# Values of two heads instead of four in the first stage of a fused layer-norm, attention and sign-network kernel

**Profiler page.** One profiled execution on the slowest core, in us unless ns is written; L12 is line 12 of the kernel. 1 busy time (PEld: TensorE's weight loads), 2 busy tenths in 40 slices (PEclk: granted clock), 3 DMA queues, 4 the chain that ended last, 5 costly groups with the idle time before them and its releaser, 6 DMA issues.

```text
span 4051.7 us, 65464 instructions; the slowest of 8 cores (4032.3 to 4051.7 us)
## 1 busy us (share of the span) xinstructions
PE 3955.3 (98%) x20224; PEld 1924.4 (47%) x20224; DVE 2875.0 (71%) x3115; ACT 2711.6 (67%) x2875; POOL 1431.3 (35%) x1042
## 2 busy tenths in 40 slices
PE   6899999999999999999999999999999999999999
PEld 3444444555555555555555555555554423444444
DVE  6547877777677777767777776777776788666666
ACT  4459888787787878777887887888788894000000
POOL 0015444333243333424333332434331112455544
PEclk9899999999999999999999999999999999999999
DMA  7864454444444444444444444444443175888774
GB/s 258 213 210 157 157 172 155 136 152 150 150 140 145 142 147 145 149 147 141 146 142 147 146 149 146 141 145 142 146 134 117 70 160 125 202 207 196 172 182 130
DMA packets 417865, 629.26 MB, mean 155 GB/s; under 512 B 234368, under 2 KB 300928, under 8 KB 403072
## 3 DMA queue, kind: packets, MB, share of 16 engines
q1 hardware_dynamic: 403712, 557.95, 46.2%
q10 hardware_dynamic: 13824, 67.12, 5.5%
HBM read 477.15 MB, written 92.27 MB: 141 GB/s over the span
## 4 chain that ended last, share of the span: by engine, by line
PE 91%; DVE 3%; ACT 3%; issue 2%; DMA 1%; DVEq 0%; ACTq 0%; SPq 0%
PE pj L729 21%; PE psA L822 20%; PE avb L840 20%; PE psA L917 11%; PE pj L742 8%; PE pj L898 3%; PE psA L707 2%; ACT pT L1342 2%; PE avb L898 1%; PE mc L898 1%; PE mc L683 1%; DVE rec L1111 1%; DMA xr<-x 1%; PE psA L664 1%; PE mc L849 1%
## 5 line engine op out<-in xcount | busy, mean ns | idle before, releaser
L1342 ACT ACTIVATE pT<-psA,negc 128x1024 bf16<-128x1024 f32 x2048 | 2248.9, 1113 | 507.3 <-PE psA L822 495.0
L822 PE MATMUL psA<-kv 128*128 128x512 bf16 x4096 | 1219.3, 379 | 23.4 <-ACT pT L1342 21.2
L840 PE MATMUL avb<-pT,kv 128*128 128x512 bf16 x4096 | 1199.4, 379 | 0.4 <-ACT pT L1342 0.4
L729 PE MATMUL pj<-xc,WT 128*128 128x512 bf16 x4096 | 1113.3, 380 | 1.5 <-ACT xc L1270 1.5
L575 POOL TENSOR_TENSOR sq<-kv 128x512 bf16<-128x512 bf16 x256 | 285.4, 1115 | 2069.8 <-ACT kv L1257 900.6
L822 PEld LDWEIGHTS psA<-kv 128*128 128x128 bf16 x4096 | 385.6, 98 | 534.6 <-issue 110.2
L729 PEld LDWEIGHTS pj<-xc,WT 128*128 128x128 bf16 x4096 | 400.8, 98 | 485.9 <-issue 5.9
L1099 DVE TENSOR_TENSOR acc<-acc,tmp 128x2048 bf16<-128x2048 bf16 x384 | 591.2, 1540 | 41.4 <-DVE tmp L1096 1.9
L840 PEld LDWEIGHTS avb<-pT,kv 128*128 128x128 bf16 x4096 | 399.2, 98 | 360.1 <-issue 10.0
L1111 DVE RECIPROCAL rec<-mc 128x512 f32<-128x512 f32 x128 | 429.8, 3358 | 179.8 <-PE mc L849 179.6
L1096 DVE TENSOR_TENSOR tmp<-pT 128x2048 bf16<-128x2048 bf16 x384 | 537.2, 1399 | 28.2 <-ACT pT L1342 25.8
(11 more groups left out here) (111 smaller groups left out, 2874.9 us busy)
## 6 DMA issues: line engine op xcount, KB each, us to landing
xc<-s_xn SPq DMA_DIRECT2D x120, 2048.0 KB, 8.8
xr<-x ACTq DMA_DIRECT2D x32, 1024.0 KB, 6.7
xp<-x SPq DMA_DIRECT2D x128, 256.0 KB, 4.9
xq<-x SPq DMA_DIRECT2D x64, 512.0 KB, 5.4
oc<-s_o SPq DMA_DIRECT2D x16, 2048.0 KB, 13.0
out<-xq ACTq DMA_DIRECT2D x64, 512.0 KB, 6.6
wst<-wq SPq DMA_DIRECT2D x16, 1024.0 KB, 6.0
s_xn<-xc SPq DMA_DIRECT2D x32, 512.0 KB, 4.8
```

What stands on the lines that cost most here:

```text
L729: ins = pe.matmul(pj[G % 2].ap(), WT[MAT[kind]][hw % 2][:, ic * 128:(ic + 1) * 128], xv[:, :, ic, :], start=(ic == 0), stop=(ic == NIC - 1 ...
L822: ins = pe.matmul(psA[U % 2][:, j * 512:(j + 1) * 512], kT[h % 2][:, kt * 128:(kt + 1) * 128], qT[h % 2][:, qc * 512:(qc + 1) * 512], star ...
L840: ins = pe.matmul(avb.ap(), V[(h // 2) % 2][:, kt * 256 + (h % 2) * 128:kt * 256 + (h % 2) * 128 + 128], pT[(U // 4) % 3][:, (U % 4) * 102 ...
L1342: act.activation(pT[q % 3][:, (U % 4) * 1024:(U % 4 + 1) * 1024], psA[U % 2].ap(), AF.Exp, bias=negc[h % 2][:, 2:3]).then_inc(S("exd"), 1)
```

**Starting point.**

| what | value |
|---|---|
| timed executions, two | 4345.56 and 4806.82 us, median 4576.19 us |
| the profiled execution's own time | 4053.22 us |
| its span, slowest core (eight: 4032.3 to 4051.7) | 4051.7 us |
| PE busy | 3955.3 us (98%) |
| DVE busy | 2875.0 us (71%) |
| ACT busy | 2711.6 us (67%) |
| POOL busy | 1431.3 us (35%) |
| chain that ended last, by engine | PE 91%, DVE 3%, ACT 3%, issue 2%, DMA 1% |
| mean granted TensorE clock of the cores | 0.994 to 0.997 |

**Computes.**

```python
xn = layernorm(x)                                    # x: (8, 4096, 2048)
def lora_linear(x, W, b, Bm, Am):
    return x @ W.T + b + 0.5 * (x @ Bm.T) @ Am.T     # rank 16
q, k, v = (split16(lora_linear(xn, ...)) for each)   # 16 heads of 128
attn = softmax(q @ k.T * 128 ** -0.5)
att = lora_linear(merge(attn @ v), Wo, bo, Bo, Ao)
a = sign(layernorm(xn) * gamma + beta)
ffn = (a @ sign(weight - mean(weight, axis=1)).T + bias) * alpha
out = x + att + ffn
```

**Change tried.** The first stage computes the values of heads 0 and 1 only. The value blocks 2 and 3 come later in the list of blocks, and their values are projected in the loop during heads 0 and 1 (`has_v`). All eight blocks of the first stage are turned by TensorE, and the two transposing DMAs there go. The order of turnings, merges and weight loads follows.

```diff
-    blocks = [("v", 0), ("v", 1), ("v", 2), ("v", 3), ("q", 0), ("k", 0), ("q", 1), ("k", 1)]
+    blocks = [("v", 0), ("v", 1), ("q", 0), ("k", 0), ("v", 2), ("v", 3), ("q", 1), ("k", 1)]
...
-    NTW = 6
+    NTW = 8
...
-            return (0, 5, 7, 8)[i] if i < 4 else i + 6
-        return i + 1 if i < 4 else 3 * i - 6
+            return (0, 3, 5, 6, 8, 9, 10, 12, 14, 15, 16, 18)[i] if i < 12 else i + 8
+        return (1, 2, 4, 7, 11, 13, 17, 19)[i]
...
     def has_v(QC):
-        return 2 <= QC // NQC <= 13
+        return QC // NQC <= 13
...
             for t in range(NT):
                 store_xn(t)
-                if t in (2, 3):
-                    sp.wait_ge(S("mAe"), 4 * (t + 2) + 4)
-                    load_w(t + 4)
-                if t in (7, 8):
-                    place_w(t - 1)
+                if t in (4, 5):
+                    sp.wait_ge(S("mAe"), 4 * t + 4)
+                    load_w(t + 2)
...
             def values_A(t):
                 tile_there(t)
                 if t == 0:
-                    for j in range(4):
+                    for j in range(2):
                         weights_there(j)
                 if t >= 2:
                     pe.wait_ge(S("vevA"), t - 1)
-                wv = WvT.ap().rearrange("p (g c n) -> p g c n", g=2, n=256)
-                bank = obank[t % 2]
+                bank = obank[t % 2][:, 0:256]
                 for ic in range(NIC):
                     ins = pe.matmul(bank, xc[(t // 4) % 2][:, (t % 4) * D + ic * 128:(t % 4) * D + (ic + 1) * 128],
-                                    wv[:, :, ic, :], start=(ic == 0), stop=(ic == NIC - 1), skip_group_check=True)
+                                    WvT[:, ic * 256:(ic + 1) * 256], start=(ic == 0), stop=(ic == NIC - 1), skip_group_check=True)
                 ins.then_inc(S("vmA"), 1)
...
             turn_w(0)
-            merge_A(2, 0, 4)
             turn_w(1)
-            merge_A(3, 0, 4)
-            turn_w(2)
-            turn_w(3)
-            merge_A(4, 0, 2)
+            merge_A(2, 0, 2)
             values_A(0)
             turn_x(1)
-            merge_A(4, 2, 4)
-            turn_w(4)
+            merge_A(2, 2, 4)
+            turn_w(2)
             turn_x(2)
             for t in range(1, NT - 4):
                 c = t // 4
-                j = {1: 5, 4: 6, 5: 7}.get(t)
+                j = {1: 3, 4: 4, 5: 5, 8: 6, 9: 7}.get(t)
...
-                if qc == 0 and h >= 4:
+                if qc == 0 and h >= 2:
```

VectorE and ScalarE follow in the same order; VectorE's eviction of the first stage's values handles 256 columns in place of 512:

```diff
-                dve.tensor_tensor(
-                    kv.ap().rearrange("p (g x) -> p g x", g=2)[:, :, t * 256:(t + 1) * 256],
-                    obank[t % 2].rearrange("p (g x) -> p g x", g=2),
-                    bvb.ap().rearrange("p (g x) -> p g x", g=2), ALU.add).then_inc(S("vevA"), 1)
+                dve.tensor_tensor(V[0][:, t * 256:(t + 1) * 256], obank[t % 2][:, 0:256], bvb[:, 0:256],
+                                  ALU.add).then_inc(S("vevA"), 1)
```

More of the change, by code:

```diff
@@ L351, in place_w @@
                     g, r = divmod(row, 2)
-                    if g in (2, 3):
+                    if g == 2:
                         sp.wait_ge(S("vmA"), NT)
-                    elif g >= 4:
+                    elif g >= 3:
                         sp.wait_ge(S("pjm"), gi["v", v_visit(g - 2, 1, 7)] + 1)
@@ L1032, in _ @@
             rank_part(3)
-            merged_A(2)
             turned_a("w", 1)
[L1035 to L1039, removed]
             stats(1)
@@ L1045, in _ @@
             turned_a("x", 1)
-            merged_A(4)
-            rank_part(6)
-            turned_a("w", 4)
+            merged_A(2)
+            rank_part(4)
+            turned_a("w", 2)
             turned_a("x", 2)
@@ L1125, in v_evict @@
                     dve.wait_ge(S("ld_bv"), 16 * (g + 1))
-                    dve.wait_ge(S("avq"), 4 * NQC * (2 * g - 2))
+                    if g >= 2:
+                        dve.wait_ge(S("avq"), 4 * NQC * (2 * g - 2))
                 k0 = (4 * c + 2 * (h % 2)) * 256
@@ L1285, in _ @@
             turned_b("x", 0)
-            for j in range(4):
-                turned_b("w", j)
+            turned_b("w", 0)
+            turned_b("w", 1)
             rsqrt_x(1)
@@ L1295, in _ @@
             load_x(5)
-            turned_b("w", 4)
+            turned_b("w", 2)
             rsqrt_x(3)
@@ L1306, in _ @@
             turned_b("x", 3)
-            turned_b("w", 5)
+            turned_b("w", 3)
             rsqrt_x(5)
@@ L1316, in _ @@
                 turned_b("x", t - 1)
+                if t in (7, 8, 11, 12):
+                    turned_b("w", {7: 4, 8: 5, 11: 6, 12: 7}[t])
                 if t % 4 == 2 and t >= 6:
```

**Forecast.** TensorE bounds the warm first stage, after a 31.07 us stall; after the change, DMA transfers bound its steady tiles. First stage 67 us less, heads 0 and 1 50 us more: 17 us faster, 4,560 us, range 4,330 to 4,700.

**Outcome.** New time over old: 1.0056, so slower.

The kernel got slower, by 0.56%: the ratio of its time to the kernel before is 1.0056, 95% interval 1.0038 to 1.0073. The profiled execution after took 4075.04 us, its slowest core 4073.4 us.

A forecast was written before the change was run, and what follows sets the result against it.

The forecast's parts named there:

- the stall: First stage: 31.07 us chain wait for one x tile, put down to two DMA-turned weight tiles; 28 us net saved.
- The loop's price: Heads 0 and 1, TensorE's path: values added in 16 chunks, 3.0 us each, 48 us; 50 us in the sum.
- The steady tiles: First stage, about 20 tiles: from TensorE's 6.07 us to 4.7 us of transfers; 1.3 us each, 26 us saved.
- The early tiles: First stage, eight tiles ahead of the steady ones: some 0.8 us saved each, 6 us.
- The last four tiles: End of the first stage: the four last values, done without loads, save 7 us.
- The forecast's way to be slower: First stage: x loads, stores, late weight loads collide; tiles near 5.7 us; 31 + 12 us back against 53, 4,586 us.
- The level: Whole kernel: 4,560 us, range 4,330 to 4,700, from executions of 4,053 (profiled), 4,346 and 4,807 us (timed).

**Why the prediction was wrong.**

The forecast was 4560 us, 17 us or 0.4% faster, as 67 us less in the first stage against 50 us more in the loop. Measured: 0.56% slower, about 4055 to 4075 us, as 26.4 us less against 47.7 more.

**The main cause.** Half of the first stage's values matmuls were moved to heads 0 and 1 of the loop. TensorE has little slack there (idle for 11.8 of 362.2 us before), so they cost nearly their full price: its busy time rose by 52.8 us, and heads 0 and 1 went from 362.2 to 409.9 us, 47.7 us more (means of eight cores). In the first stage the same matmuls freed TensorE, but once a tile took less of TensorE, loads of x and the fixed order of the engines set the pace, and the whole stage, with the stall removed as well, gave back only 26.4 us. The two halves were also run apart. With TensorE turning the weight tiles and no values moved, the kernel took 0.9977 of its time before (0.9965 to 0.9988). Putting the move on top of that turned 0.9977 into 1.0056. With the move alone it took about 4089 us beside 4049 to 4059.

**The loop's price, 48 to 50 us: right in number, in part by luck.** It was read from two stretches of the loop with and without values, and came to 47.7 us. But 5.1 us of these are not the price of values. As the loop begins, TensorE now waits 2.7 to 8.3 us for normalised x that is loaded back from DRAM, which it did not do before; the forecast had no such term. The values themselves cost 42.6 us.

**The steady tiles, 26 us: the step that failed most.** The forecast had a tile fall from 6.07 to 4.7 us, on the ground that a DMA share of 0.77 over 6.07 us is 4.7 us of transfers, and that this, the largest busy time, would be the new length. It credited 1.3 us to each of some 20 tiles. Measured, four tiles went from 24.5 us to 22.8 us, 0.43 us a tile; over 16 tiles that is 6.9 us. Two things were wrong in it. A DMA share scaled to 1.0 is not what the load and store streams reach: over 90 us of the changed stage core 4 moved 275 GB/s at a share of 0.79, and with more loads in flight (three waits of the order taken out) 268 GB/s at 0.85, each load landing after 9.2 instead of 6.8 us. And the busy time of each engine says nothing of the order in which they wait: with half the bytes to load and the same order, four tiles still took 21.8 us. Only with both eased did they come to 20.3 us. TensorE alone would need 17.4 (four times 1.73 us of values and 0.89 us of turning, and a projection of 6.91 us); what holds the last 2.9 us was not tested. Part of the loss went by the clock: with gaps in its work TensorE's granted clock was 0.948 from 155 to 220 us, where it had been 1.00 (means of eight cores). Each limit hid the other, so that removing the waits of the order alone left the kernel at 1.0050, and issuing loads earlier at 1.0058.

The Trainium skill, HBM Reference, section Specifications (TRN2), gives an effective 358 GB/s per core when both cores of a pair stream. From 155 to 220 us the eight cores of the changed kernel moved 269 to 295 GB/s; no run here reached that figure over such a stretch, and none tells why.

**The stall, 28 us: mis-sized.** The forecast took a chain piece of 31.07 us, the load of one x tile behind the two DMA transposes, as time to win. The cause was right: with those two tiles turned by TensorE it is gone. Its size was not. For its first 19 us TensorE still had work, and it idled 18.24 us; that was on the slowest core, and the mean loss over the eight was 10.8 us. And turning a weight tile by TensorE was priced at what the transposes themselves take, while each cost 3.7 us, most of it waiting for VectorE. With those two tiles turned by TensorE and nothing else changed, the kernel gained 9.3 us in place of 28.

**The early tiles, 6 us: near in number, not by the saving that was named.** Smaller values matmuls were to bring 0.8 us on each of eight tiles. The stretch up to the eighth tile got 7.1 us shorter: 9.0 us up to the first projection, where two weight blocks fewer are merged and turned now, less 1.9 us behind it. No run separates the two causes.

**The last four tiles, 7 us: there, and mostly lost again.** From the last projection to the loop it takes 7.4 us less, as the last values matmuls are half as long. But the load of normalised x for the loop, which had landed before they ended, now lands after them: that is the wait of 5.1 us. Together the two leave some 2.3 us.

**The forecast's way to be slower** had nearly the right mechanism, tiles held near 5.7 us by the feed, and that is what they took (22.8 us for four). It gave the stall its full 31 us and so ended at 10 us slower; with the stall's measured worth it would have been some 30, where 23 us were measured.

**The level, 4560 us with a range of 4330 to 4700, was wrong too.** It was laid on two timed executions, 4346 and 4807 us. The profiled execution of the kernel before, at 4053 us, stood beside them, and the executions compared here repeat it (4053.7 to 4055.2 us).

**What to carry to other kernels.**

Moving work out of a stage pays only as far as that stage stays bound by it. Before crediting the full saving, work out the next limit, and distrust the largest busy time as its size: the next limit is often an order of waits, and there may be two of them at nearly the same level. The place that receives the work has to have slack; in two heads where TensorE was busy for 97% of the time, 52.8 us of added matmuls cost 42.6 us. And look at what the shortened work used to hide: here it was a load that had landed in time, and then kept TensorE waiting for 5.1 us. The Trainium skill, Perfetto Trace Analysis, section Optimization Strategy, says that interleaving stretches in which different engines are the most contended may bring time; this change went the other way, taking matmuls out of the stage with the transfers and adding them to the stage with little TensorE slack, and the 47.7 us against 26.4 us are in line with it.

A wait in the chain is worth the idle time of the engine that sets the pace, not its own length, and on several cores it is worth what the slowest of them loses. Look at the same stretch on all cores before taking it as a saving.

**What the runs showed of the hardware.**

Two weight tiles turned by DMA, 0.5 MB each and one after the other, filled the DMA engines and slowed everything behind them: the second took 31.4 us to land, the first 6.2, and from 120 to 130 us the core moved 74 GB/s at a share of 1.34. A load of x that otherwise lands in 6.7 us took 31 us. With both turned by TensorE no group of four tiles from tile 8 on took more than 24.7 us on cores 0 to 5. The loss was very uneven, 0 to 21 us on eight cores with the same program.

With gaps of about 2 us in its work, TensorE's granted clock was 0.91 in most windows of 20 us of the first stage on the slowest core (a mean of stretches at 1.2 and at 2.4 GHz), where it had been 1.00, all at 2.4 GHz, while it was always busy; some projections of 32 matmuls then took 8.5 instead of 7.07 us. After the wait of 5.95 us at the start of the loop, three matmuls took 1.44 us in place of 0.81. So a part of what freeing TensorE gave went to its clock; no run took that part by itself. The Trainium skill, TensorE: Matmul & The Clock Gate, section HAM oscillation, describes a TensorE that waits for DMA between short bursts and starts each at the low clock. The trace here agrees in part: 20.00 us busy of 20 at a clock of 1.00 before and 15.87 of 20 at 0.91 after, but not every burst starts low, as 22 of the 32 projections that begin the four groups of tiles 12 to 27 on the eight cores still took 7.07 us.
